# Routing probabilities ahead of gate products, a tile table in parts, and a first expert turn between two shared products

### What does this kernel compute?

```python
router = xf @ gate_w.T                              # 8 experts
probs = jax.nn.softmax(router.astype(jnp.float32), axis=1).astype(x.dtype)
top_p, top_i = jax.lax.top_k(probs, 2)
combine = jnp.zeros((n, E), dtype=x.dtype).at[jnp.arange(n)[:, None], top_i].set(top_p)
h1 = jnp.einsum('nc,efc->enf', xf, expert_fc1)      # f = 176
h2 = jnp.einsum('nc,efc->enf', xf, expert_fc2)
h = jax.nn.silu(h1) * h2
out_e = jnp.einsum('enf,ecf->enc', h, expert_proj)
y = jnp.einsum('ne,enc->nc', combine, out_e)
s1 = xf @ shared_fc1.T                              # f = 704
s2 = xf @ shared_fc2.T
shared = jax.nn.silu(s1) * s2 @ shared_proj.T
y = y + jax.nn.sigmoid(xf @ shared_gate_w.T) * shared
```

### What does the change do?

In the second layer's shared slots 2, 4 and 6 VectorE does the pending low part and the probabilities before it waits for the slot's Silu, instead of after the gate product; ScalarE's casts for those low parts are placed ahead of the exponentials. `dve_meta` is cut into three parts: in the first layer they move from slot 6 to slots 7 (behind the sum of the first group), 8 and 9, in the second the last part moves from slot 8 to slot 9. TensorE turns the first expert tile between the last two shared projections; the expert stage's waits for the gate products and for the sum of the second group move to the first expert's hidden product and first projection.

```diff
-        def pe_shared(pe, n0, m0, steps, between={}):
+        def pe_shared(pe, n0, m0, steps, between={}, ahead=lambda pe: None):
...
             pe_shared_project(pe, m0 + 1, MC - 2)
+            ahead(pe)
             pe_shared_project(pe, m0 + 1, MC - 1)
...
         def pe_expert_hidden(pe, l, i, at):
             z = NT * l + i
             pe.wait_ge(xT_done, z + 1)
+            if i == 0:
+                pe.wait_ge(u32_done, MC * (NG * l + 2))
...
         def pe_expert_project(pe, l, i, at):
             z = NT * l + i
             pe.wait_ge(uxl_done, z + 1)
+            if i == 0:
+                pe.wait_ge(ysum_done, NG * l + 2)
...
+        def pe_experts_ahead(pe, l):
+            pe.wait_ge(meta_done, 2 * (l + 1))
+            pe.wait_ge(bias_done, 3)
+            pe_expert_tokens(pe, l, 0)
+
         def pe_experts(pe, l):
             at = {}
-            pe.wait_ge(meta_done, 2 * (l + 1))
-            pe.wait_ge(ysum_done, NG * l + 2)
-            pe.wait_ge(u32_done, MC * (NG * l + 2))
-            pe.wait_ge(bias_done, 3)
...
             weights(0)
-            pe_expert_tokens(pe, l, 0)
...
-        def act_shared(act, m0, steps):
+        def act_shared(act, m0, steps, placed=()):
...
-                if i:
-                    cast(q - 1)
+                if i and i - 1 not in placed:
+                    act_shared_cast(act, q - 1)
...
-        def dve_shared(dve, m0, steps):
+        def dve_shared(dve, m0, steps, ahead={}, placed=()):
...
             for i in range(2 * MC):
                 q, c = MC * m0 + i, i % MC
                 r_ = rows_of(c)
+                for step_ in ahead.get(i, ()):
+                    step_(dve)
                 dve.wait_ge(silu_done, q + 1)
...
-                if i:
-                    low(q - 1)
+                if i and i - 1 not in placed:
+                    dve_shared_low(dve, q - 1)
...
-                1: [lambda e: act_high_out(e, 10, 2), lambda e: act_exp_routes(e, NG + 1)],
+                1: [lambda e: act_high_out(e, 10, 2), lambda e: act_shared_cast(e, MC * NG + 1),
+                    lambda e: act_exp_routes(e, NG + 1)],
...
-                                6: [dve_value_bias, lambda e: dve_rank(e, 3), lambda e: dve_meta(e, 0)],
-                                7: [lambda e: dve_shared_sum(e, 0, 0)], 8: [dve_out_bias]})
+                                6: [dve_value_bias, lambda e: dve_rank(e, 3)],
+                                7: [lambda e: dve_shared_sum(e, 0, 0), lambda e: dve_meta(e, 0, 0)],
+                                8: [lambda e: dve_meta(e, 0, 1), dve_out_bias], 9: [lambda e: dve_meta(e, 0, 2)]})
...
-                2: [lambda e: dve_shift(e, 5), lambda e: dve_routes_probs(e, NG + 1)],
+                2: [lambda e: dve_shift(e, 5)],
...
-                4: [lambda e: dve_routes_probs(e, NG + 2)],
...
-                6: [lambda e: dve_routes_probs(e, NG + 3)],
...
-                8: [lambda e: dve_meta(e, 1)]})
+                8: [lambda e: dve_meta(e, 1, 0), lambda e: dve_meta(e, 1, 1)], 9: [lambda e: dve_meta(e, 1, 2)]},
+                {2: [lambda e: dve_shared_low(e, MC * NG + 1), lambda e: dve_routes_probs(e, NG + 1)],
+                 4: [lambda e: dve_shared_low(e, MC * NG + 3), lambda e: dve_routes_probs(e, NG + 2)],
+                 6: [lambda e: dve_shared_low(e, MC * NG + 5), lambda e: dve_routes_probs(e, NG + 3)]},
+                placed=(1, 3, 5))
```

More of the change, by code:

```diff
@@ L864, in act_ffn, with act_shared_cast @@
                     step(act)
-        def act_shared(act, m0, steps):
[L868 to L871, removed]
+        def act_shared_cast(act, q):
+            r_ = rows_of(q % MC)
+            act.wait_ge(u32_done, q + 1)
+            nc.scalar.copy(uh[r_, q % 3, :], u32[r_, q % 3, :]).then_inc(uh_done, 1)
+        def act_shared(act, m0, steps, placed=()):
             for i in range(2 * MC):
@@ L877, in act_shared @@
                                      scale=1 / WS).then_inc(silu_done, 1)
-                if i:
-                    cast(q - 1)
+                if i and i - 1 not in placed:
+                    act_shared_cast(act, q - 1)
                 for step in steps.get(i, ()):
                     step(act)
-            cast(MC * (m0 + 2) - 1)
+            act_shared_cast(act, MC * (m0 + 2) - 1)
         def act_experts(act, l):
@@ L1025, in dve_rank, with dve_meta @@
             nc.vector.tensor_copy(sidx[:, :, group], spos[:, :, group]).then_inc(sidx_done, 1)
-        def dve_meta(dve, l):
+        def dve_meta(dve, l, part):
             def one(v):
@@ L1032, in dve_meta @@
             tile_ = one(table)[:, T_TILE:T_TILE + NT]
[L1033 to L1058, removed]
@@ L1059, in dve_meta @@
-            step(dve, nc.vector.tensor_reduce(gpos, moved, AX.X, ALU.add))
-            nc.vector.tensor_tensor(gidx.rearrange("p j t -> p (j t)"), gpos, spos.rearrange("p j t -> p (j t)"),
-                                    ALU.add).then_inc(gidx_done, 1)
+            if part == 0:
+                dve.wait_ge(count_ready, l + 1)
+                step(dve, nc.vector.tensor_tensor(over,
+                                                  bank[1][:, COUNT:COUNT + NE].unsqueeze(2).to_broadcast(
+                                                      [P, NE, CAP // P]),
+                                                  table[:, T_STEP:T_STEP + CAP // P].unsqueeze(1).to_broadcast(
+                                                      [P, NE, CAP // P]), ALU.is_gt))
+                step(dve, nc.vector.tensor_reduce(etiles, over, AX.X, ALU.add))
+                step(dve, nc.vector.tensor_tensor_scan(eend, table[:, T_ONE:T_ONE + NE], etiles, 0.0, ALU.mult, ALU.add))
+                step(dve, nc.vector.tensor_scalar(one(eskip), one(etiles), -float(P), float(CAP), ALU.mult, ALU.add))
+            elif part == 1:
+                step(dve, nc.vector.tensor_tensor(one(past),
+                                                  one(eend)[:, 0:NE - 1].unsqueeze(1).to_broadcast([1, NT, NE - 1]),
+                                                  tile_.unsqueeze(2).to_broadcast([1, NT, NE - 1]), ALU.is_le))
+                nc.vector.tensor_reduce(one(tsum)[:, 0, :], one(past), AX.X, ALU.add)
+                step(dve, nc.vector.tensor_tensor(one(pskip), one(past),
+                                                  one(eskip)[:, 0:NE - 1].unsqueeze(1).to_broadcast([1, NT, NE - 1]),
+                                                  ALU.mult))
+                step(dve, nc.vector.tensor_reduce(one(tsum)[:, 1, :], one(pskip), AX.X, ALU.add))
+                nc.vector.tensor_scalar(one(tmeta)[:, 0, :], one(tsum)[:, 0, :], float(ES), None,
+                                        ALU.mult).then_inc(meta_done, 1)
+                nc.vector.scalar_tensor_tensor(one(tmeta)[:, 1, :], tile_, float(P), one(tsum)[:, 1, :], ALU.mult,
+                                               ALU.add).then_inc(meta_done, 1)
+            else:
+                step(dve, nc.vector.tensor_tensor(eshift, eend, etiles, ALU.subtract))
+                step(dve, nc.vector.scalar_tensor_tensor(eshift, eshift, float(P), table[:, T_BASE:T_BASE + NE], ALU.mult,
+                                                         ALU.subtract))
+                step(dve, nc.vector.tensor_tensor(moved, oh.rearrange("p j t e -> p (j t) e"),
+                                                  eshift.unsqueeze(1).to_broadcast([P, 2 * NG * GT, NE]), ALU.mult))
+                step(dve, nc.vector.tensor_reduce(gpos, moved, AX.X, ALU.add))
+                nc.vector.tensor_tensor(gidx.rearrange("p j t -> p (j t)"), gpos, spos.rearrange("p j t -> p (j t)"),
+                                        ALU.add).then_inc(gidx_done, 1)
@@ L1180, in dve_ffn_sum, with dve_shared_low @@
                 dve.wait_ge(fsum_done, f + 1)
-        def dve_shared(dve, m0, steps):
[L1184 to L1188, removed]
+        def dve_shared_low(dve, q):
+            r_ = rows_of(q % MC)
+            dve.wait_ge(uh_done, q + 1)
+            dst = ul[:, q % 3, :] if q % MC < MC - 1 else uh[0:ML, q % 3, :]
+            nc.vector.tensor_tensor(dst, u32[r_, q % 3, :], uh[r_, q % 3, :], ALU.subtract).then_inc(ul_done, 1)
+        def dve_shared(dve, m0, steps, ahead={}, placed=()):
             for i in range(2 * MC):
@@ L1197, in dve_shared @@
                                                ALU.mult).then_inc(u32_done, 1)
-                if i:
-                    low(q - 1)
+                if i and i - 1 not in placed:
+                    dve_shared_low(dve, q - 1)
                 for step_ in steps.get(i, ()):
                     step_(dve)
-            low(MC * (m0 + 2) - 1)
+            dve_shared_low(dve, MC * (m0 + 2) - 1)
         def dve_shared_sum(dve, n, m):
@@ L2004, in _ @@
                                   6: [lambda e: pe_counts(e, 0), lambda e: pe_rank(e, 3)],
-                                  7: [pe_value_bias]})
```

(13 more changed lines are left out.)

### What did one profiled run look like?

The page is one execution under the profiler, slowest core; times in us unless marked ns, Lnnn a source line. Parts: engine busy times, 40 slices in busy tenths (PEclk is TensorE's granted clock), DMA queues, the critical chain, the costliest instruction groups (busy, mean ns, idle before and its releaser), DMA issues.

```text
span 918.7 us, 19447 instructions
## 1 busy us (share of the span) xinstructions
PE 820.6 (89%) x6236; PEld 478.1 (52%) x6236; DVE 656.8 (71%) x1667; ACT 504.9 (55%) x1068; POOL 235.4 (26%) x255
## 2 busy tenths in 40 slices
PE   3989898888889998978799999999987788999994
PEld 2666575555556665545334444444344445666553
DVE  6788888777556665685788888888756765666566
ACT  5645546464256643555467767777754743666431
POOL 2201111055300007732251221122111662000273
PEclk9999999999999999999799999999999889999998
DMA  9399210012223322453401011001000122343243
GB/s 335 136 399 411 71 45 1 1 59 81 70 93 122 124 91 85 143 154 97 121 20 38 22 39 34 22 19 37 1 1 1 52 92 76 115 128 118 82 124 126
DMA packets 56301, 86.94 MB, mean 95 GB/s; under 512 B 7908, under 2 KB 44900, under 8 KB 56036
## 3 DMA queue, kind: packets, MB, share of 16 engines
q1 hardware_dynamic: 49648, 68.96, 22.8%
q0 software_dynamic: 6144, 16.79, 5.8%
q10 hardware_dynamic: 432, 0.17, 0.1%
HBM read 41.00 MB, written 45.35 MB: 94 GB/s over the span
## 4 chain that ended last, share of the span: by engine, by line
PE 65%; DVE 21%; ACT 6%; issue 4%; POOL 2%; DMA 1%; SPq 0%; ACTq 0%; DVEq 0%; POOLq 0%
PE mid L626 8%; PE mid L686 8%; PE ybank L1614 8%; PE mid L1526 6%; PE low L1579 5%; PE ybank L709 5%; PE ybank L647 4%; PE ybank L585 3%; PE ybank L1579 3%; DVE x L1222 2%; PE mid L696 2%; PE low L676 2%; PE mid L569 2%; PE low L1410 2%; PE mid L1529 1%
## 5 line engine op out<-in xcount | busy, mean ns | idle before, releaser
L1538 DVE TENSOR_REDUCE mxs<-mid 128x1 f32<-128x512 f32 (+3 forms) x384 | 188.0, 549 | 38.9 <-PE mid L1529 29.9
L1592 ACT ACTIVATE shared<-low 128x512 f32<-128x512 f32 (+2 forms) x192 | 91.3, 505 | 54.6 <-PE low L1579 53.7
L1268 POOL DMA_INDIRECT shared<-scratch_outputs,shared x32 | 31.8, 994 | 214.5 <-DMA scratch_outputs<-hT 205.4
L686 PE MATMUL mid<-wh,shared 128*128 x312 | 85.0, 321 | 1.1 <-ACT shared L889 1.1
L876 ACT ACTIVATE shared<-mid 128x512 f32<-128x512 f32 (+1 forms) x48 | 28.6, 595 | 96.3 <-PE mid L626 96.3
L1196 DVE SCALAR_TENSOR_TENSOR shared<-mid,shared 128x512 f32<-128x512 f32 (+1 forms) x48 | 33.2, 691 | 62.0 <-PE mid L626 48.9
L647 PE MATMUL ybank<-wh,shared 128*128 128x256 f16 x352 | 66.7, 274 | 11.8 <-DVE shared L1188 8.9
L861 ACT ACTIVATE hT<-mid,small 128x512 f16<-128x512 f32 x64 | 43.1, 686 | 48.1 <-PE mid L569 47.9
L585 PE MATMUL ybank<-wh,hT 128*128 128x256 f16 x256 | 60.3, 277 | 6.8 <-DVE x L1176 6.7
L889 ACT COPY shared<-low 128x512 f16<-128x512 f16 x78 | 45.4, 585 | 37.0 <-PE low L676 36.8
L1233 DVE SCALAR_TENSOR_TENSOR shared<-mid,shared 128x176 f32<-128x176 f32 x78 | 26.7, 342 | 51.4 <-ACT shared L893 51.4
(11 more groups left out here) (322 smaller groups left out, 2092.3 us busy)
## 6 DMA issues: line engine op xcount, KB each, us to landing
scratch_tokens<-shared SPq DMA_DIRECT2D x34, 512.0 KB, 7.4
stage<-in_w SPq DMA_DIRECT2D x20, 535.5 KB, 7.1
hT<-scratch_tokens SPq DMA_DIRECT2D x78, 128.0 KB, 2.1
scratch_outputs<-hT SPq DMA_DIRECT2D x78, 128.0 KB, 1.9
scratch_operands<-hT SPq DMA_DIRECT2D x48, 128.0 KB, 1.9
shared<-scratch_operands SPq DMA_DIRECT2D x16, 208.0 KB
x<-in_x SPq DMA_DIRECT2D x4, 512.0 KB, 9.7
out_x<-x SPq DMA_DIRECT2D x4, 512.0 KB, 3.3
```

Source lines behind the costliest of these rows:

```text
L686: last = nc.tensor.matmul(mid[:, i % 2, 0:2 * FE], xT[:, i % 2, h, k, :], ws[:, bass.ds(at + (O_EX + k * 2 * FE), 2 * FE)], start=(k == 0 ...
L1538: nc.vector.tensor_reduce(mxs[:, at:at + 1], src[:, 0:keys_of(v)], AX.X, ALU.max).then_inc(mx_done, 1)
L1592: nc.scalar.activation(prob_t[s % 3][:, j, c0:512], s_bank[e % 3][:, c0:512], ACT.Exp, scale=1 / SS).then_inc(exp_done, 1)
```

### How long did it take before?

| what | value |
|---|---|
| median of 3 runs (lowest, highest) | 920.84 us (918.98, 921.2) |
| the profiled execution, its span | 920.47 us, 918.7 us |
| busy share of PE, DVE, ACT, POOL | 89%, 71%, 55%, 26% |
| shared stage of the first layer, 203 to 252 us: PE busy, PE clock | 41.66 us, 1.00 |
| shared stage of the second layer, 722 to 774 us: PE busy, PE clock | 43.34 us, 0.90 |
| 252 to 262 us and 774 to 784 us: PE clock | 0.83, 0.83 |
| last probabilities of the second layer (L989 to L1008) | 749.77 to 753.69 us |
| their exponentials (L843); the Silu (L876) and gate product (L1196) between | end at 746.39; begin at 747.71 and 748.33 us |
| tile table of the first layer (L1034 to L1060) | ends at 234.23 us |
| tile table of the second layer, first part to last | 760.62 to 765.13 us |

### Faster or slower?

Run time went down by 1.6%.

The changed kernel takes 905.52 us (median of 4 runs, 904.61 to 906.57) against 919.91 us for the kernel before in the same comparison: ratio 0.9843, 95% interval 0.9823 to 0.9864, 14.4 us less. The profiled execution took 904.91 us, its span is 15.5 us shorter than before.

The account below looks back on a forecast made before the run. TensorE sets the pace, held up by VectorE's routing work. Routing 6, table 2.5 and seams 4.6 sum to 13.1 us, of which 12 were taken: 909 us, range 903 to 915.

Parts of the forecast that it names:

- the two seams: Last shared product to first expert product, both layers: first turn and sum wait moved, about 2.3 us saved twice, 4.6 us.
- the routing of the second layer: Second layer's shared stage: probabilities put ahead give back 6 us of the 7.8 us that TensorE stands idle.
- the tile table: First layer: spread behind the sum that frees the projection's accumulator, the 4.5 us table gives 2.5 us back.
- 1.2 us for loading the weight offset and turning the second tile: At each seam: the part of TensorE's idle time (2.7 and 2.56 us) expected to stay after the change.
- 1 to 2 us a seam that the clock might give back: Possible extra gain at each seam from TensorE's clock, 1 to 2 us.
- about 2 us back in each of the three rounds: Second layer's shared stage: TensorE idle time regained per routing round with probabilities ahead, 6 us in all.
- the term that the prediction counted as nothing: Second layer's routing: the half-clock stretches that follow TensorE's idle time, counted as no gain.
- how long the exponentials lay ready before the probabilities: Second layer's shared stage: exponentials ready about 2 us before VectorE starts the probabilities, over 3 us in the middle round.
- the gate products that would come to stand behind the probabilities: Second layer's shared stage: later gate products named among the first waits that gains may turn into; no separate size.
- the arrival of the first rows: Experts' start: arrival of the first expert rows named among the first waits that gains may turn into; no separate size.
- The strongest slower way: Gate products behind a 3.8 us probability chain hold TensorE 3 us more per round, seams keep their wait: 927 us.

### Why was the prediction right, and which of its terms were off?

Forecast were 909 us (903 to 915), faster; measured 905.52 us against 919.91 us. Direction, range and the three places were right. The terms were 4.6 us for the two seams (the passages from the last product of the shared expert to the first product of the experts, one in each layer), 6 us for the routing of the second layer and 2.5 us for the tile table, 13.1 us, of which it took 12; measured were 14.4 us. That the sum fits owes something to errors that cancel.

**The main cause is the moved wait at the seams.** With the whole seam undone, and the rest of the change kept, the kernel took 911.69 us, ratio 0.9915 (0.9891 to 0.9939) instead of 0.9843 (0.9823 to 0.9864): 6.6 us of the 14.4 us, the largest part though not half. With the waits moved but the first expert turn behind the last product, it took 903.81 us (0.9838), all of the gain; with the turn between the products but the waits in their old place, 911.18 us (0.9910), so the turn alone brought none that the times can show. What TensorE needn't do any more is wait for VectorE to add the second group's projection to `x` (1.66 us) before it may start on the experts, whose own first write to that accumulator comes some products later. The wait for the gate products moved with it and was never tried alone; in the trace before, the last gate product was done at 249.06 us and the sum at 253.90, so it is the sum that held.

**The seam was sized too small, at 2.3 us each.** The prediction left 1.2 us for loading the weight offset and turning the second tile; it named 1 to 2 us a seam that the clock might give back, but left them out of its sum. From the last gate product to the first expert product the first seam shrank from 7.64 to 4.11 us, by 3.5 us: with nothing to wait for, the offset's load leaves no gap between the last shared product and the second turn. Behind it the clock stays at 1.00 in the next 10 us, where it was 0.83 before, and 1.3 us more come from that: from the first expert product to the first expert projection, without idle time in either trace, it was 5.15 us before and 3.82 us after. (The projection is 4.9 us closer to the last gate product, 7.93 instead of 12.79 us.) The second seam gave 2.2 us, mostly because the rows of its first tile landed 0.88 us late.

**The routing was sized wrongly, in its kind of gain.** The step that failed is "about 2 us back in each of the three rounds", 6 us of TensorE's idle time. Measured between the instants at which VectorE reads the rank, the last result of a round, the first round became 1.6 us later, the second and third gained 2.9 and 1.9 us, and the end of the stage another 1.4 us: 4.5 us in all. Of these only 0.9 us are less idle time (17.28 to 16.40 us). The other 3.7 us are the same 761 matmuls running at a granted clock of 0.98 instead of 0.95, the term that the prediction counted as nothing. (It had also read how long the exponentials lay ready before the probabilities too short: 3.2, 3.6 and 3.4 us, not about 2 us and over 3 in the middle round.) The clock's part is luck in some measure: in another execution with this order of the routing the same matmuls took 89.19 us instead of 87.61, and 89.33 us with the old order put back, so how much of the 3.7 us the change causes stays open.

The first round lost because an operation of 0.15 us, on which ScalarE's next normalization depends, came to stand behind the probabilities: ScalarE idled 2.26 us for it, and TensorE waited 5.0 us for the rank. With only that operation put ahead of the probabilities, the wait fell to 2.5 us and the kernel took 902.36 us (0.9811). The first reading of the rank then came 67.6 us after the end of attention, against 70.0 with the whole change and 68.4 before. The prediction had thought of the gate products that would come to stand behind the probabilities, and not of this operation.

**And most of the routing's gain doesn't reach the end.** With the probabilities alone put back behind the gate products the kernel took 907.02 us (0.9857, 0.9835 to 0.9879), which the times can't tell from the changed kernel. The trace says why: the second layer's stage now runs against GpSimd's scatter of the rows to DRAM, 1.3 us for each of 24 instructions in a row, and TensorE waits 1.9 us for rows at the experts' start. With late probabilities that wait is gone and the expert stage is 2.4 us shorter, against 3.1 us lost in the routing; by the other kernels' traces it may be as little as 1 us. The prediction had named the arrival of the first rows as one of the two likeliest new waits; it had not seen that the scatter sets it.

**The table was right, if anything a little small.** Forecast were 2.5 us. With the table back in one piece the wait of 2.9 us for the first group's sum came back and the kernel took 907.41 us (0.9872), 2.7 us more, within the spread of the times. The traces are sharper: the first layer's shared stage took 51.86 us before and 48.81 to 48.83 us in all six kernels with the table in parts, 3.05 us less.

**The strongest slower way didn't come.** It was that gate products behind the chain of probabilities hold TensorE by 3 us in each round. They never show among TensorE's waits by themselves; what the delay did was to hold the rank through ScalarE, in one round.

The three parts, each undone alone, cost 6.6, 2.7 and 1.3 us, 10.6 together, less than 14.4: routing and second seam stand in for each other, and stretches of the profiles that the change leaves untouched differ between executions, the attention by 1.6 us and the start of the kernel by 4.3 us. How the rest divides stays open at these intervals of about 2 us.

### What carries over to other kernels?

Look for the first instruction that truly needs a wait: a stage's opening wait on an accumulator can often move to the first write of that accumulator, and that move was the largest part of what this change gave, 6.6 of 14.4 us. When a chain is put ahead of other work on an in-order engine, list the small operations that fall behind it and who waits for them, here 0.15 us of work worth 2.5 us of TensorE's wait. Before shortening a producer, check which engine feeds the next stage and how much slack it has: here 10.8 us lay between the end of the last scatter and the turn of the first expert tile before, and 4.7 us after, all of it the landing of the scatter and the loading of the rows, for which TensorE waits.

### What was unexpected of the hardware?

Less idle time came with shorter matmuls: the same 761 took 91.28, 87.61 and 86.50 us at mean granted clocks of 0.95, 0.98 and 1.00, between its levels of 1.2 and 2.4 GHz. But an idle time of 2.5 to 2.6 us was followed by a clock of 1.00 in one seam and 0.83 in the other seam of the same execution, and the same wait of 2.90 us for the first group's sum by 1.00 from 238 to 242 us in the kernel before and by 0.60 in the kernel with the table put back. So a gap's price can't be read from its length, and a gain of the clock that one pair of traces shows may not come again. The Trainium skill ("TensorE: Matmul & The Clock Gate", Part 1) ties the clock to how busy the engine has been lately; the runs agree in direction, and these gaps show that the length of one is not enough to tell.

A switch of ScalarE's function table cost its 1.28 us and nothing that shows beside it. ScalarE's timeline after:

```profile
726.73 0.23 ACT L848 ACTIVATE shared<-shared 128x36 f32<-128x36 f32 x1
726.98 1.28 ACT L881 ACT_TABLE_LOAD   x1
728.27 0.60 ACT L881 ACTIVATE shared<-mid 128x512 f32<-128x512 f32 x1
```

The exponential ends at 726.96, the load starts at 726.98 and the Silu at 728.27 us. The Trainium skill ("ScalarE: Activation LUTs", What ACT_TABLE_LOAD costs) gives about 1283 ns for the load, which agrees, and a drain of about 1380 ns beside it, which does not show here.
